# Two-layer graph attention: destination rows through PSUM and one PSUM slot for the sums in the first edge loop

## The diff under test

In the first edge loop:

- ScalarE copies ("lifts") the gathered destination row of tile t+2 into PSUM at column 3072 (banks 6 and 7), and VectorE's additions read it there, as the second loop already does. The destination gathers get semaphores of their own.
- TensorE's sums of a tile use one pair of banks (slot 0) in place of two pairs in turn. The fold's bank becomes 2. The fold of tile t+1 stands ahead of all four edges of tile t, where it stood behind the first.
- On ScalarE the save of tile t-1 and then the lift of tile t+2 stand ahead of the third run of products of tile t, where the save stood behind it.
- VectorE's maximum and subtraction of tile t-1 stand behind the first addition of tile t, and both additions of a tile ahead of both ReLUs. Its loop is unrolled by six tiles, where it was three.
- GpSimd issues each source gather as soon as the sum that frees its row is done, where it issued them two by two.

```diff
@@ -105,7 +105,7 @@
         in_head = sb("in_head", [P, H1])
         head_of = sb("head_of", [P, P])
-        A_BANK = 4
+        A_BANK, FOLD_BANK, FD_AT = 4, 2, 3072
         diags = lnwb[:, :].rearrange("p (r g n) -> p r g n", r=RING, g=G)
         assert RING * G * P == 2 * D
...
@@ -335,9 +337,9 @@
         heads = (H1, 1)
         GROUPS = ((0, 1), (2, 3), (4,))
         BY_ACT = 4
-        SLOTS = (2, RING)
+        SLOTS = (1, RING)
         assert LOOPS % 2 == 0
-        PER = (5, 4)
+        PER = (4, 4)
         FOLD = 6
         FW = HD // FOLD + 1
         ORDER = ((0, 1, 3, 2), (0, 1, 2, 3))
@@ -550,16 +552,15 @@
             for t in range(QT):
                 po.indirect_dma_start(srcq[:, t, :], None, src_win,
                                       bass.IndirectOffsetOnAxis(ap=e0i[:, t:t + 1], axis=0)).then_inc(srcq_in, 16)
-            def sources(l, t, u, half):
-                for j in (2 * half, 2 * half + 1):
-                    po.indirect_dma_start(gring[:, u, j, :], None, fs_table[l],
-                                          bass.IndirectOffsetOnAxis(ap=srcq[:, t, j:j + 1], axis=0))\
-                        .then_inc((rows_in_a, rows_in_b)[half][l][u], 16)
+            def source(l, t, u, j):
+                po.indirect_dma_start(gring[:, u, j, :], None, fs_table[l],
+                                      bass.IndirectOffsetOnAxis(ap=srcq[:, t, j:j + 1], axis=0))\
+                    .then_inc((rows_in_a, rows_in_b)[j // 2][l][u], 16)
             def destinations(l, t, u):
                 po.indirect_dma_start(fring[:, u, :], None, fd_table[l],
                                       bass.IndirectOffsetOnAxis(ap=dstrow[:, t:t + 1], axis=0))\
-                    .then_inc(rows_in_a[l][u], 16)
+                    .then_inc(rows_in_d[l][u], 16)
             def first_gathers(l):
...
@@ -588,14 +589,13 @@
                 first_gathers(l)
                 for t in range(RING, QT):
                     u = t % RING
-                    po.wait_ge(dlt_ready[l], t - (RING - 1))
+                    po.wait_ge(fd_up[l], t - (RING - 1))
                     destinations(l, t, u)
                     if l == 0:
                         weigh3(t - RING)
-                    po.wait_ge(sum_mm[l], (t - RING) * G + 2)
-                    sources(l, t, u, 0)
-                    po.wait_ge(sum_mm[l], (t - RING) * G + 4)
-                    sources(l, t, u, 1)
+                    for at, j in enumerate(ORDER[l]):
+                        po.wait_ge(sum_mm[l], (t - RING) * G + at + 1)
+                        source(l, t, u, j)
                 if l == 0:
                     for t in range(QT - RING, QT):
                         weigh3(t)
...
@@ -634,7 +634,12 @@
                     act.wait_ge(exp_done[l], t + 1)
                     for j in range(G - 2 if tail else G - 1):
                         if tail and j == 1:
-                            save(0, t - 1, (t - 1) % 2)
+                            save(0, t - 1, 0)
+                        if not tail and j == 2:
+                            if not isinstance(t, int) or t:
+                                save(0, t - 1, 0)
+                            if early is not None:
+                                lift(0, *early)
                         for h in range(H1):
                             at = h * (HD + 1)
                             part = gring[:, u, j, at:at + HD]
@@ -649,12 +654,13 @@
                         nc.scalar.activation(diags[:, u, j, :], ident[:, :], ACT.Copy,
                                              scale=dlt[:, u, j, 0:1]).then_inc(prod_ready[l], 1)
-            def lift(t, u, trip):
-
-                act.wait_ge(rows_in_a[1][u], (trip + 1) * 48)
+            def lift(l, t, u, trip):
+
+                wide = (ROW, D + 2)[l]
+                act.wait_ge(rows_in_d[l][u], (trip + 1) * 16)
                 if not isinstance(t, int) or t:
-                    act.wait_ge(loop_step[1], t * PER[1] - 2)
-                nc.scalar.activation(psf[:, 3072:3072 + D + 2], fring[:, u, 0:D + 2], ACT.Copy).then_inc(fd_up, 1)
+                    act.wait_ge(loop_step[l], t * PER[l] - 2)
+                nc.scalar.activation(psf[:, FD_AT:FD_AT + wide], fring[:, u, 0:wide], ACT.Copy).then_inc(fd_up[l], 1)
             def save(l, t, slot):
                 act.wait_ge(sum_mm[l], (t + 1) * G)
@@ -693,25 +699,27 @@
                     act.wait_ge(tbl_stored[k], stored_count(l, k, 2 * NC))
                 assert QT == LOOPS * RING + 1
                 if l == 0:
+                    lift(0, 0, 0, 0)
+                    lift(0, 1, 1, 0)
                     for t in range(SIX):
-                        weigh(0, t, t % RING)
-                        if t:
-                            save(0, t - 1, (t - 1) % 2)
-                    with act.Fori(1, LOOPS // 2) as i:
+                        weigh(0, t, t % RING, False, (t + 2, (t + 2) % RING, (t + 2) // RING))
+                    with act.Fori(1, LOOPS // 2 - 1) as i:
                         for u in range(SIX):
-                            weigh(0, i * SIX + u, u % RING)
-                            save(0, i * SIX + (u - 1), (u - 1) % 2)
+                            weigh(0, i * SIX + u, u % RING, False,
+                                  (i * SIX + (u + 2), (u + 2) % RING, i * 2 + (u + 2) // RING))
+                    for t in range(QT - 1 - SIX, QT - 1):
+                        weigh(0, t, t % RING, False, (t + 2, (t + 2) % RING, (t + 2) // RING) if t + 2 < QT else None)
                     weigh(0, QT - 1, 0, True)
                 else:
-                    lift(0, 0, 0)
+                    lift(1, 0, 0, 0)
                     for t in range(RING):
-                        lift(t + 1, (t + 1) % RING, (t + 1) // RING)
+                        lift(1, t + 1, (t + 1) % RING, (t + 1) // RING)
                         if t > 1:
                             save(1, t - 2, t - 2)
                         weigh(1, t, t)
                     with act.Fori(1, LOOPS) as i:
                         for u in range(RING):
-                            lift(i * RING + (u + 1), (u + 1) % RING, i + 1 if u == RING - 1 else i)
+                            lift(1, i * RING + (u + 1), (u + 1) % RING, i + 1 if u == RING - 1 else i)
                             save(1, i * RING + (u - 2), (u - 2) % RING)
                             weigh(1, i * RING + u, u)
                     save(1, QT - 3, (QT - 3) % RING)
@@ -1051,36 +1059,33 @@
                 def pair(half, wide):
                     two = slice(2 * half, 2 * half + 2)
-                    fd = psf[:, 3072:3072 + wide] if l else fring[:, u, 0:wide]
-                    return mark(tt(z[:, two, 0:wide], gring[:, u, two, 0:wide], bc(fd, 1, 2), ALU.add))
-
-                ve.wait_ge(rows_in_a[l][u], (trip + 1) * 48)
+                    return mark(tt(z[:, two, 0:wide], gring[:, u, two, 0:wide], bc(psf[:, FD_AT:FD_AT + wide], 1, 2),
+                                   ALU.add))
+
+                ve.wait_ge(rows_in_a[l][u], (trip + 1) * 32)
+                ve.wait_ge(fd_up[l], t + 1)
                 if l == 0:
                     if not first:
                         ve.wait_ge(folded, t)
                     a01 = pair(0, ROW)
+                    if not first:
+                        shifted(t - 1, (u - 1) % RING)
+                    ve.wait_ge(rows_in_b[l][u], (trip + 1) * 32)
+                    a23 = pair(1, ROW)
                     need(a01)
                     relu_weigh(0).then_inc(z_ready, 1)
-                    ve.wait_ge(rows_in_b[l][u], (trip + 1) * 32)
-                    a23 = pair(1, ROW)
                     need(a23)
                     b23 = mark(relu_weigh(1))
                     need(b23)
                     r23 = mark(nc.vector.tensor_reduce(lgt[:, 2:4, :],
                                                        z[:, 2:4, :].rearrange("p j (h d) -> p j h d", h=H),
                                                        axis=AX.X, op=ALU.add))
+                    assert r23 == per
                     ve.wait_ge(folded, t + 1)
                     nc.vector.tensor_reduce(lgt[:, 0:2, :],
-                                            ps[:, 6, 0:2 * H * FW].rearrange("p (j h n) -> p j h n", j=2, h=H),
+                                            ps[:, FOLD_BANK, 0:2 * H * FW].rearrange("p (j h n) -> p j h n", j=2, h=H),
                                             axis=AX.X, op=ALU.add).then_inc(fold_read, 1)
-                    ve.wait_ge(fold_read, t + 1)
-                    need(r23)
-                    m = mark(nc.vector.tensor_reduce(maxima(l, t), lgt[:, :, :].rearrange("p g h -> p h g"),
-                                                     axis=AX.X, op=ALU.max))
-                    need(m)
-                    tt(dlt[:, u, :, :], lgt[:, :, :], bc(maxima(l, t), 1, G), ALU.subtract).then_inc(dlt_ready[l], 1)
                 else:
-                    ve.wait_ge(fd_up, t + 1)
```

(47 more changed lines are left out.)

## What the kernel has to compute

```python
def gatv2(x, src, dst, Ws, bs, Wd, bd, attn):        # layer 1: H=8, D=96; layer 2: H=1, D=768
    H, D = attn.shape
    fs = (x @ Ws + bs).reshape(-1, H, D)
    fd = (x @ Wd + bd).reshape(-1, H, D)
    e = jax.nn.leaky_relu(fs[src] + fd[dst], 0.2)
    logits = jnp.einsum('ehd,hd->eh', e, attn)
    m = jax.ops.segment_max(logits, dst, num_segments=N)
    ex = jnp.exp(logits - m[dst])
    denom = jax.ops.segment_sum(ex, dst, num_segments=N)
    alpha = ex / denom[dst]
    out = jax.ops.segment_sum(alpha[:, :, None] * fs[src], dst, num_segments=N)
    return jax.nn.elu(out)

h = relu(layernorm(x))
h1 = layer_norm(gatv2(h, src, dst, W1s, b1s, W1d, b1d, attn1).reshape(N, DIM) + h, ln1_w, ln1_b)
out = x + layer_norm(gatv2(h1, src, dst, Wos, bos, Wod, bod, attno).reshape(N, DIM), lno_w, lno_b)
```

## Where the time went without the edit

| what | value |
|---|---|
| time, median of 3 runs (lowest to highest) | 1141.22 us (1139.04 to 1141.45) |
| the profiled execution: its time, its span | 1141.73 us, 1139.9 us |
| busy share of the span: TensorE matmul, VectorE, ScalarE, GpSimd | 83%, 86%, 46%, 55% |
| the same between 250 and 350 us, in the first edge loop | 85.9%, 95.3%, 75.8%, 79.3%; 198 GB/s by DMA |
| ScalarE idle ahead of the exponent (L633), 150 to 550 us, 40 tiles | 94.4 us, ended by VectorE's dlt (L1081) |
| TensorE idle ahead of the sums (L1423), 150 to 550 us | 57.2 us: 33.4 ended by ScalarE's rows (L641), 23.8 by GpSimd's (L583) |
| GpSimd, one gather of source rows (L555), 150 to 550 us | mean 1.309 us |
| ScalarE in one tile: exponent (L633), run of 24 products (L641) | 0.26 us, 6.48 us |
| ScalarE, save of one tile's sums (L668 twice, L670) | 0.84 and 0.16 us |
| TensorE: one half of a fold (L1404, L1406); sums of three edges (L1423) | 0.40 and 1.30 us; 4.07 us |

### One profiled run, no edit

How to read it: one execution, slowest core, us unless ns; L and a number is a source line. 1 busy time by engine, 2 the same in 40 slices (tenths; PEclk the granted TensorE clock), 3 DMA queues, 4 the chain that set the end, 5 groups by cost and what they waited for, 6 DMA issues and landing times.

```text
span 1139.9 us, 14204 instructions
## 1 busy us (share of the span) xinstructions
PE 941.3 (83%) x3938; PEld 621.1 (54%) x3938; DVE 977.6 (86%) x1440; ACT 529.6 (46%) x1689; POOL 627.7 (55%) x542
## 2 busy tenths in 40 slices
PE   5999288888888888898899999468777777778995
PEld 3655265555555555565488755234444444444885
DVE  6675699999999999999797765499999999998965
ACT  2000277777777777777581310044444444443013
POOL 1176578877878788778200002257777777772000
PEclk9999699999999999999899999879999999999998
DMA  8312647766767676766300514358888888884201
GB/s 286 112 58 61 220 144 219 202 205 191 214 185 209 187 210 199 202 182 202 138 2 1 194 56 154 131 169 280 279 278 280 280 281 278 282 280 128 80 29 40
DMA packets 46958, 203.16 MB, mean 178 GB/s; under 512 B 9222, under 2 KB 10360, under 8 KB 46664
## 3 DMA queue, kind: packets, MB, share of 16 engines
q0 software_dynamic: 35776, 170.96, 48.4%
q1 hardware_dynamic: 11144, 31.73, 7.7%
HBM read 190.43 MB, written 12.23 MB: 178 GB/s over the span
## 4 chain that ended last, share of the span: by engine, by line
PE 32%; DVE 27%; issue 19%; POOL 17%; DMA 2%; ACT 2%; DVEq 1%; SPq 0%; ACTq 0%; POOLq 0%
PE ps L1325 14%; POOL gring L555 14%; DVE z L1055 13%; PE ps L1455 11%; DVE z L1102 7%; PE ps L1423 4%; POOL fring L560 3%; DVE lgt L1073 2%; PE ps L1458 1%; DMA gring<-fs_table,srcq 1%; DVE z L1107 1%; DVE gmax L1078 1%; DMA fring<-fd_table,dstrow 1%; PE ps L1406 1%; PE ps L1312 1%
## 5 line engine op out<-in xcount | busy, mean ns | idle before, releaser
L555 POOL DMA_INDIRECT gring<-fs_table,srcq x344 | 415.7, 1208 | 272.1 <-DMA fs_table<-vres 134.2
L1423 PE MATMUL ps<-gring,lnwb 128*128 128x388 f32 x688 | 240.2, 503 | 84.9 <-ACT lnwb L649 84.9
L1423 PE MATMUL ps<-gring,ident 128*128 128x388 f32 x688 | 254.9, 511 | 62.6 <-ACT gring L641 38.7
L641 ACT ACTIVATE gring<-gring 128x96 f32<-128x96 f32 x1024 | 276.8, 361 | 1.4
L1423 PEld LDWEIGHTS ps<-gring,lnwb 128*128 128x128 f32 x688 | 129.4, 193 | 193.7 <-ACT lnwb L649 90.3
L1423 PEld LDWEIGHTS ps<-gring,ident 128*128 128x128 f32 x688 | 124.2, 193 | 167.8 <-ACT gring L641 60.5
L1055 DVE TENSOR_TENSOR z<-gring,fring 128x1552 f32<-128x1552 f32 x86 | 152.8, 1777 | 14.7 <-DMA fring<-fd_table,dstrow 10.7
L1107 DVE SCALAR_TENSOR_TENSOR z<-z,a 128x770 f32<-128x770 f32 x172 | 158.5, 959 | 1.5
L1055 DVE TENSOR_TENSOR z<-gring,ps 128x1540 f32<-128x1540 f32 x86 | 150.9, 1755 | 9.6 <-ACT ps L657 9.5
L1102 DVE SCALAR_TENSOR_TENSOR z<-z,ps 128x1536 f32<-128x1536 f32 x86 | 150.9, 1754 | 2.9
L1455 PE MATMUL ps<-vres,gring 128*128 x564 | 144.6, 397 | 3.0 <-POOLq L610 1.0
(11 more groups left out here) (262 smaller groups left out, 804.7 us busy)
## 6 DMA issues: line engine op xcount, KB each, us to landing
gring<-fs_table,srcq POOLq DMA_INDIRECT x344, 4.6
fs_table<-vres SPq DMA_DIRECT2D x10, 388.0 KB, 2.4
fd_table<-vres SPq DMA_DIRECT2D x8, 388.0 KB, 2.4
gring<-in_L_gnn_W1s_dram SPq DMA_DIRECT2D x1, 2304.0 KB, 11.1
vres<-in_L_gnn_W1d_dram SPq DMA_DIRECT2D x1, 2304.0 KB, 18.2
gring<-in_L_gnn_Wos_dram SPq DMA_DIRECT2D x1, 2304.0 KB, 8.4
vres<-in_L_gnn_Wod_dram SPq DMA_DIRECT2D x1, 2304.0 KB, 10.5
h_saved<-vres SPq DMA_DIRECT2D x1, 1920.0 KB, 8.9
```

Of the source, the lines that this page charges most:

```text
L555: po.indirect_dma_start(gring[:, u, j, :], None, fs_table[l], bass.IndirectOffsetOnAxis(ap=srcq[:, t, j:j + 1], axis=0))\
L641: last = nc.scalar.activation(part, part, ACT.Copy, scale=gring[:, u, j, at + HD:at + HD + 1])
L1423: last = mm(ps[:, bank + hf, 0:HALF], by, gring[:, u, j, hf * HALF:(hf + 1) * HALF], start=(at == 0), stop=(at == G - 1), skip_group_check ...
```

## Expected

VectorE was taken to bound the first edge loop: 0.54 us a tile saved, 0.14 taken back for the fold, leaves 0.40 times 42, 17 us. Less 1 and 1.5 us at the ends, a 14 us gain: 1128 us, 1119 to 1141.

## On the chip

New time over old: 0.9764, so faster.

The kernel took 1113.26 us (median of 4 runs, 1111.37 to 1114.16), against 1140.43 us for the kernel before in the same session: a ratio of 0.9764, 95% interval 0.9749 to 0.9779, 27 us faster. The profiled execution has a span of 1111.7 us, against 1139.9.

A forecast was written before the change was run, and what follows sets the result against it.

The forecast's parts named there:

- VectorE sets the pace, and the gain is the pauses between its operations: First edge loop: VectorE's eight operations a tile set the pace; the change removes none but spaces them.
- 0.54 us a tile, 0.3 at the maximum and twice 0.13 at the additions: VectorE, first edge loop: independent operations placed between dependent ones save 0.3 us at the maximum, 0.13 twice, 0.54 a tile.
- 0.14 us a tile taken back for the fold, 5.9 us: First edge loop: VectorE wants TensorE's fold about 3.4 us behind its ReLU, before 5.2, costing 0.14 us a tile.
- The period of the first loop is 9.76 us: First edge loop: VectorE's eight operations repeat every 9.76 us, second addition to second addition, nearly without a pause.
- The lift to PSUM shortens GpSimd's gathers, off the path: First edge loop: with destination rows in PSUM, GpSimd's gathers, 1.3 us each, may shorten, but are off the path.
- Lift, saves and one PSUM slot fit: First edge loop: ScalarE needs about 8.7 us, below 9.3, TensorE 8.5 to 8.9, so one PSUM slot suffices.
- A lift ahead of the loop, 1 us, and a later end, 1.5 us: Losses at the first loop's ends: one lift before the first tile, 1 us; four sums behind the last fold, 1.5.
- The rival, that ScalarE and TensorE would tie VectorE down at 10.0 us a tile: First edge loop: lift, save and product chains, semaphore hops and clock dips cost 10 us more, 1151 us; slower 0.13.

## Afterwards

### Why the prediction was wrong

The main cause of the measured gain is that VectorE, the engine that sets the pace of the first edge loop, pauses less between its operations: a tile went from a mean of 9.96 us to 9.22, 31.3 us over 42 tiles, and 28.2 us reached the span. It takes two parts of the change together. The change without the lift (ScalarE's copy of the destination row into PSUM) brought 9.5 us (1131.97 us against 1141.52), the change without VectorE's new order nothing (1140.87 us), the whole 27 us. The one PSUM slot, the place of the fold and the single gathers were in all these kernels and were not undone one by one; nor was VectorE's trip of six tiles in the new order. The forecast was 1128 us with 1119 as its lower end; the time was 1113.26 us. The direction was right, the size half. Two terms of the sum failed: the period of the loop, read off one tile, missed 6.9 us of pauses, most of them at branches, and the 5.9 us taken back for the fold did not come.

- *VectorE sets the pace, and the gain is the pauses between its operations.* Right. Its busy share between 250 and 350 us rose from 95.3% to 99.3%, and putting only the maximum and subtraction back at the end of their own tile cost 15 us (1128.51 us).
- *0.54 us a tile, 0.3 at the maximum and twice 0.13 at the additions.* Right within 0.04 us, though the parts add up to 0.56: the short tiles went from 9.76 to 9.18 us, 0.34 of it at the maximum. The part of the additions is hardly seen in the time: with each ReLU right behind its addition again the tile was 0.12 us longer, 5.0 us over the loop, and the kernel took 1112.37 us. The first fold, in time there, gave 2.7 us back, and 4.4 of the 5.0 us that it gained behind the loop went with TensorE's granted clock, which was lower in the changed kernel's execution (four matmuls of the last sum took 2.91 us at 0.60 there, and 1.57 at 1.00).
- *0.14 us a tile taken back for the fold, 5.9 us.* Mis-sized: VectorE waited 3.0 us for the fold in the whole loop, 1.65 in the first tile, 1.30 in the second and nothing in the others. The 3.4 us from ReLU to the fold's end held a wait of 0.5 us behind a sum that TensorE was still working on; in the new order TensorE stands idle 0.95 us when the ReLU ends, and the fold ends about 3.1 us after it.
- *The period of the first loop is 9.76 us.* This is the step that failed most. It was read off one tile; every third one took 10.29, the mean was 9.96, and that in the changed kernel is 9.22 with no long period behind the first. Twelve times 0.53 us, three slower tiles of 10.03 near the start, and small differences at both ends make 6.9 us, which stood in no term. The long tiles are those at which VectorE's loop branches back, behind a subtraction of 0.19 us. There the next addition starts 0.62 us after the subtraction, elsewhere 0.11; in the kernel before:

```profile
425.25 0.19 DVE L1081 TENSOR_TENSOR dlt<-lgt,gmax 128x32 f32<-128x32 f32 x1
425.87 1.78 DVE L1055 TENSOR_TENSOR z<-gring,fring 128x1552 f32<-128x1552 f32 x1 [0.42 <-issue]
```

With VectorE's loop of the kernel before unrolled by six tiles in place of three the pause moved to the sixth tile (in its undisturbed stretch 10.16 us there, 9.84 at the third), so it goes with the branch; that kernel was 0.25% slower all the same (1144.07 us), as VectorE's subtraction now met GpSimd's product in 30 of 43 tiles in place of seven. In the changed kernel the branches stand behind the 0.43 us reduction and none shows. That the sequencer takes the branch there while VectorE still works is argued from the order, and no run isolates it.
- *The lift to PSUM shortens GpSimd's gathers, off the path.* The gathers did shorten, 1.304 to 0.954 us. But the lift was worth more than that, and on the path: with VectorE's additions reading the row from SBUF in the new order, GpSimd's 1.48 us product met the first addition of nearly every tile and made it 2.31 us long, 9.73 us a tile and 1131.97 us. With that product cut to one element the same kernel took 1112.35 us. The forecast had neither this cost of the new order nor the lift's part in avoiding it; that the two cancel in its sum is luck. The kernel before paid little of this: its product met the subtraction in seven tiles, made it 0.27 to 0.47 us longer in six of them, and mostly ended ahead of the next operation with two SBUF operands. The new order moved them onto each other, and the lift took the meeting away. The Trainium skill has the rule, in "SBUF — State Buffer", section "Who interferes with whom": a VectorE instruction with two SBUF inputs contends with a GpSimd instruction that reads SBUF, one with at most one such input, outside the 2-port modes, does not. By that rule, the trace agrees: a PSUM addition that starts 0.68 us before the product's end keeps its 1.76 us, as the reductions beside it keep theirs, and the addition from SBUF takes 2.31.
- *Lift, saves and one PSUM slot fit.* Right. ScalarE still waited 44.5 us for VectorE in 43 tiles, and TensorE's sums waited for nothing.
- *A lift ahead of the loop, 1 us, and a later end, 1.5 us.* The sum of the two came out, partly by luck. The first addition started at 126.30 us, where it started at 126.34, since in this execution the rows had come earlier; the kernels with the lift started it at 125.9 to 127.1 us, those without at 124.5 to 126.3, which is about 1 us. The first reduction came 1.44 us later because both additions stand ahead of the first ReLU and the first fold is late: with the old order of the additions and the lift it came at 135.13 us, where it came at 135.10 before. The end was 1.23 us longer, but about 1.6 us of it is the low clock in the changed kernel, and the clock was low for a time in the end of the kernel before too (0.79), so the 1.5 us are not tested.

Laid out again: 42 times 0.58 is 24.4, and 6.9 for the long tiles make the 31.3 of the loop; less 1.4 and 1.2 that leaves 28.7. The forecast had 22.7 less 5.9 less 2.5, or 14, which from 1141 gives 1127 and not 1128. The missed terms are 6.9 (long tiles), 5.9 (fold, whose wait in the first two tiles is already in the measured times) and 1.7 (size of the tile's gain).

The rival, that ScalarE and TensorE would tie VectorE down at 10.0 us a tile, did not come about: all periods behind the first took 9.18 or 9.19 us.

### What to carry to other kernels

Where one engine sets the pace of a loop, take its period from all trips and not from one: a pause that comes only at a branch or in some tiles is a term of its own. Put short operations that need each other behind a long independent one, and keep them from the end of the loop's body: the branch behind them cost 0.4 to 0.5 us a trip here. Before moving an operation of VectorE with two SBUF operands, see what GpSimd computes at that moment in the new order: a meeting costs the engine that is on the path, and one operand in PSUM avoids it.

### What the runs showed of the hardware

- A VectorE operation with both operands in SBUF is held up by a GpSimd product in SBUF that is under way. The addition started 0.67 us before the product's end takes 2.31 us in place of 1.77; a subtraction started 0.40 us before it takes 0.46 in place of 0.19. It goes the other way too: a product that started 0.3 us after such an addition, once in the kernel before, took 2.78 us in place of 1.48. A reduction, or an addition with one operand in PSUM, keeps its time (1.77 and 1.76 us), and so does the product beside it.
- GpSimd's issue of an indirect gather takes 0.95 us alone and mostly 1.7 or 2.2 us beside an addition from two SBUF operands; it then ends 0.8 to 0.9 us after the addition. With the lift all are 0.94 to 0.98 us.
- A branch back of VectorE's loop behind a 0.19 us subtraction shows ahead of the next operation as a pause of 0.42 us in most trips of the kernel before, and of 0.30 to 0.54 us in three others; behind a 0.43 us reduction none shows. Fewer branches are not faster by themselves: with a trip of six tiles in place of three VectorE's subtraction met GpSimd's product in most tiles, 396 ns in the mean against 235, and the time rose by 0.25%.
- TensorE's granted clock behind the loop differed between kernels that do the same work there: a stretch of 165.0 to 165.6 us at 0.99 took 168.3 to 168.7 us at 0.96.
